# A linear-attention layer on one core: the sums over a head's features taken feature-major

**Trace summary.** How to read it: one execution, slowest core, us unless ns; L and a number is a source line. 1 busy time by engine, 2 the same in 40 slices (tenths; PEclk the granted TensorE clock), 3 DMA queues, 4 the chain that set the end, 5 groups by cost and what they waited for, 6 DMA issues and landing times. The chain is left out here.

```text
span 1208.7 us, 22148 instructions
## 1 busy us (share of the span) xinstructions
PE 1007.9 (83%) x6500; PEld 838.5 (69%) x6501; DVE 911.0 (75%) x2482; ACT 664.3 (55%) x1669; POOL 600.5 (50%) x654
## 2 busy tenths in 40 slices
PE   5988796279999769999999999999820999999940
PEld 4984475234444359999999999999720888888930
DVE  2777785579997644687888898898563788888858
ACT  1367312989994354666666576664320666666620
POOL 1130001557883222356767677776573366666640
PEclk9998898589999968999988899998655999999975
DMA  7000343033332140000001000000014222222239
GB/s 190 2 3 3 88 139 88 6 119 118 119 114 106 36 107 1 1 8 26 26 26 38 27 28 30 26 30 26 25 50 136 83 87 88 86 89 86 74 133 317
DMA packets 71759, 84.14 MB, mean 70 GB/s; under 512 B 17958, under 2 KB 59617, under 8 KB 69492
## 3 DMA queue, kind: packets, MB, share of 16 engines
q1 hardware_dynamic: 52340, 60.60, 16.4%
q0 software_dynamic: 8704, 18.11, 4.1%
q10 hardware_dynamic: 10624, 4.33, 1.3%
HBM read 59.33 MB, written 23.67 MB: 69 GB/s over the span
## 5 line engine op out<-in xcount | busy, mean ns | idle before, releaser
L1897 POOL DMA_INDIRECT parts<-yw,dest x144 | 141.5, 983 | 107.7 <-ACT yw L1940 72.8
L1163 POOL DMA_INDIRECT rows_of<-pay,posu x128 | 137.4, 1073 | 80.2 <-DVE pay L1526 41.0
L1153 POOL TENSOR_TENSOR kv<-qk,v 128x1024 f32<-128x1024 f32 x64 | 126.1, 1984 | 74.9 <-DVE qk L1378 70.5
L1622 PE MATMUL ps<-con,kv 128*128 128x128 f32 x1024 | 143.2, 299 | 2.0 <-POOL kv L1153 2.0
L945 PE MATMUL ps<-masked,ew 128*128 128x512 f32 x256 | 133.2, 625 | 9.2 <-DVE masked L884 8.2
L2056 PE MATMUL ps<-x_t,w1c 128*128 128x256 f32 x576 | 138.1, 383 | 0.8 <-issue 0.7
L1622 PEld LDWEIGHTS ps<-con,kv 128*128 128x128 f32 x1024 | 135.6, 213 | 2.2 <-issue 2.2
L1636 PEld LDWEIGHTS ps<-con,qc 128*128 128x128 f32 x1024 | 123.0, 197 | 0.0
L1636 PE MATMUL ps<-con,qc 128*128 128x16 f32 x1024 | 122.0, 261 | 0.0
L2056 PEld LDWEIGHTS ps<-x_t,w1c 128*128 128x128 f32 x576 | 104.9, 192 | 13.2 <-issue 1.1
L1355 DVE TENSOR_TENSOR qc<-ps,qk 128x1024 f32<-128x1024 f32 x64 | 77.8, 1215 | 45.5 <-PE ps L1622 45.2
(11 more groups left out here) (313 smaller groups left out, 2452.1 us busy)
## 6 DMA issues: line engine op xcount, KB each, us to landing
wide<-hot_dram SPq DMA_DIRECT2D x16, 1024.0 KB, 4.7
xt<-rows_of SPq DMA_DIRECT2D x72, 132.0 KB, 2.1
toep<-taps_dram SPq DMA_DIRECT2D x16, 512.0 KB, 4.0
part<-parts SPq DMA_DIRECT2D x16, 512.0 KB, 7.1
out_dram<-x_tok ACTq DMA_DIRECT2D x16, 256.0 KB, 5.7
rows<-rows_dram SPq DMA_DIRECT2D x16, 192.0 KB, 3.1
parts<-yw,dest POOLq DMA_INDIRECT x144, 2.2
rows<-rows_dram SPq DMA_DIRECT2D x16, 128.0 KB, 4.5
```

Of the source, the lines that this page charges most:

```text
L1153: nc.gpsimd.tensor_tensor(kv[g % KB][:, :, :].rearrange("p e (h d) -> p e h d", h=H), k_in, v_in, ALU.mult).then_inc(s["kv"], 1)
L1163: nc.gpsimd.indirect_dma_start(rows_of, bass.IndirectOffsetOnAxis(ap=posu[w % 2][:, slot, t:t + 1], axis=0), pay[w % PB][:, t, :], None).t ...
L1622: last = nc.tensor.matmul(cum(g)[:, e, :], kv[g % KB][:, e, :], k("upto"), start=True, stop=True)
L1897: nc.gpsimd.indirect_dma_start(parts, bass.IndirectOffsetOnAxis(ap=dest[:, u, c:c + 1], axis=0), yw[u][:, c, :], None).then_inc(s_out[u], 16)
```

**Starting point.**

| | before |
|---|---|
| median of 3 runs | 1212.35 us |
| the profiled execution | 1210.48 us, span 1208.7 us |
| TensorE busy | 1007.9 us (83%), 6500 instructions |
| VectorE busy | 911.0 us (75%) |
| ScalarE busy | 664.3 us (55%) |
| GpSimd busy | 600.5 us (50%) |
| mean granted TensorE clock | 0.888 |
| first to last start of the products of `reduced` (L1636) | 452.2 to 865.8 us |

**Task.**

```python
h = _layernorm(x, axis=-1) * (1 + ca) + sa
q, k, v = h @ Wq.T + bq, h @ Wk.T + bk, h @ Wv.T + bv      # split in heads of d = 8
q, k = softplus(q), softplus(k)
kv  = cumsum(k[:, :, :, None] * v[:, :, None, :], axis=1)  # over tokens
k1  = cumsum(k, axis=1)
num = einsum('zsD,zsDe->zse', q, kv)                       # sum over the head's 8 features D
den = sum(q * k1, axis=-1, keepdims=True)
x   = x + ga * ((num / den) @ Wo.T + bo)
t   = rmsnorm(layernorm(x) * (1 + cb) + sb) * norm_scale
top_v, top_i = top_k(t @ gate_w + gate_b, 2)               # experts: w1, swiglu, w2, b2
x   = x + gb * (h + moe(t))
```

**Change tried.** The sums over a head's features change their operands: 0/1 selectors of 32 columns (low_heads puts the 16 heads into the lower 16 columns, high_heads into the upper 16) are stationary, and qc, 128 tokens, is streamed. Each product writes 32 partitions, two features e for 16 heads, and the eight of a chunk go to four partition groups, in the order 0, 1, 2, 3 and again. The numerators are then feature-major, with (e, head) on the partitions. The denominators are built in the same way, in three partition groups; their reciprocals are spread over the features by one product per chunk (`spread`) and copied by ScalarE (rb); `divided` multiplies by them and writes the operand of Wo directly. The transposes in `attended` and the copy with bv go; Wo and bv are loaded in the order (e, head), and Wo times bv is added to the output bias once. Places in the accumulator banks, waits and the order of some steps change with it. In the last stage the bias b2 is one product of 256 columns per tile, not two of 128.

```diff
+            low_heads = sb("low_heads", [P, 2 * H], scope=sc)
+            high_heads = sb("high_heads", [P, 2 * H], scope=sc)
+            spread_of = sb("spread_of", [P, C, P], scope=sc)
...
-            rden = sb("rden", [P, C, H], scope=sc)
-            att = sb("att", [P, C, D], scope=sc)
+            rden = sb("rden", [P, P], scope=sc)
+            rb = sb("rb", [P, C * P], scope=sc)
+            bvo = sb("bvo", [P, 1], scope=sc)
...
-            LOGIT, DEN, X_TURN, STATE = 5, 5, 5, 5
-            WO, PAY_TURN, RANK = 6, 6, 6
-            ATT_TURN, BACK, K1 = 7, 7, 7
+            LOGIT, DEN, X_TURN, STATE, RANK = 5, 5, 5, 5, 5
+            WO, SPREAD, PAY_TURN = 6, 6, 6
+            BACK, K1 = 7, 7
...
+            RANK0 = (C - 1) * VE * H
+            TOTAL0 = RANK0 + max(len(r) for r in ROUTED) * C * E
+            GROUPS = P // (2 * H)
+            DP = 2 * H * (C - 1)
...
-                        sp.dma_start(bv[:, :], a["bqkv"][QK:3 * D].rearrange("(p o) -> p o", o=1)).then_inc(s["weights"], 16)
+                        by_slot = a["bqkv"][QK:3 * D].rearrange("(h e) -> h e", e=HD)
+                        for e in range(HD):
+                            sp.dma_start(bv[e * H:(e + 1) * H, :], by_slot[:, e:e + 1]).then_inc(s["slots"], 16)
...
+                    wo_by_slot = a["Wo_t"].rearrange("(h e) d -> h e d", e=HD)
+                    for e in range(HD):
+                        sp.dma_start(wo[e * H:(e + 1) * H, :], wo_by_slot[:, e, :]).then_inc(s["slots"], 16)
...
+                    nc.gpsimd.memset(low_heads[:, H:2 * H], 0.0)
+                    nc.gpsimd.memset(high_heads[:, 0:H], 0.0)
+                    nc.gpsimd.tensor_copy(low_heads[:, 0:H], k("head_of"))
+                    nc.gpsimd.tensor_copy(high_heads[:, H:2 * H], k("head_of"))
+                    for c in range(C):
+                        at = 2 * H * (c - 1) if c else H
+                        last = nc.gpsimd.tensor_copy(spread_of[:, c, :].rearrange("p (e h) -> p e h", h=H), ident[:, at:at + H].unsqueeze(1).to_broadcast([P, HD, H]))
+                    last.then_inc(s["heads"], 1)
...
-                    def attended(w):
-                        if exists(w):
-                            need(act, "att_ps", w + 1)
-                            need(act, "wo", w)
-                            nc.scalar.activation(g_t[:, :], ps[:, ATT_TURN, :], ACT.Identity, bias=bv[:, :]).then_inc(s["att_t"], 1)
+                    def spread(w):
+                        if exists(w):
+                            need(act, "spread_ps", w + 1)
+                            need(act, "att", w)
+                            nc.scalar.activation(rb[:, :], ps[:, SPREAD, :], ACT.Copy).then_inc(s["spread"], 1)
 
                     def projected(w):
...
+                    def folded():
+                        need(dve, "fold_ps", 1)
+                        nc.vector.tensor_copy(bvo[:, :], ps[:, NUM, 0:1]).then_inc(s["fold"], 1)
+                        need(dve, "fold", 1)
+                        nc.vector.scalar_tensor_tensor(mod_t[:, GA_BO, :], mod_t[:, GA1, :], bvo[:, :], mod_t[:, GA_BO, :], ALU.mult, ALU.add).then_inc(s["folded"], 1)
+
                     def divided(w):
                         if exists(w):
                             need(dve, "red", C * (w + 1))
-                            need(dve, "rden", w + 1)
-                            need(dve, "att_ps", w)
-                            nc.vector.tensor_tensor(att[:, :, :].rearrange("p c (h e) -> p c h e", h=H),
-                                                    ps[:, NUM, :].rearrange("p (c e h) -> p c h e", c=C, e=HD),
-                                                    rden[:, :, :].unsqueeze(3).to_broadcast([P, C, H, HD]), ALU.mult).then_inc(s["att"], 1)
+                            need(dve, "spread", w + 1)
+                            need(dve, "wo", w)
+                            nc.vector.tensor_tensor(g_t[:, :], ps[:, NUM, :], rb[:, :], ALU.mult).then_inc(s["att"], 1)
 
...
-                            need(dve, "att", w)
-                            nc.vector.reciprocal(rden[:, :, :].rearrange("p c h -> p (c h)"), ps[:, DEN, DEN0:DEN0 + C * H]).then_inc(s["rden"], 1)
+                            need(dve, "spread_ps", w)
+                            nc.vector.reciprocal(rden[0:DP, :], ps[0:DP, DEN, DEN0:DEN0 + P]).then_inc(s["rden"], 1)
...
+                    def fold():
+                        nc.tensor.matmul(ps[:, NUM, 0:1], wo[:, :], bv[:, :], start=True, stop=True).then_inc(s["fold_ps"], 1)
...
-                                nc.tensor.matmul(num(c), qk[w % 2][:, 0, c * P:(c + 1) * P], skv[w % 2][:, c - 1, 0:HD, :].rearrange("p e h -> p (e h)"),
-                                                 start=True, stop=False)
+                                nc.tensor.matmul(ps[:, NUM, c * P:(c + 1) * P], skv[w % 2][:, c - 1, 0:HD, :].rearrange("p e h -> p (e h)"),
+                                                 qk[w % 2][:, 0, c * P:(c + 1) * P], start=True, stop=False)
                             need(pe, "qc", g + 1)
-                            for e in range(HD):
-                                last = nc.tensor.matmul(num(c)[:, e * H:(e + 1) * H], qc[g % 2][:, e, :], k("head_of"), start=(c == 0),
-                                                        stop=(c == 0 or e == HD - 1))
+                            for half, chosen_heads in enumerate((low_heads, high_heads)):
+                                for j in range(GROUPS):
+                                    last = nc.tensor.matmul(ps[2 * H * j:2 * H * (j + 1), NUM, c * P:(c + 1) * P], chosen_heads[:, :], qc[g % 2][:, 2 * j + half, :],
+                                                            start=(c == 0 and half == 0), stop=(half == 1))
                             last.then_inc(s["red"], 1)
...
-                    def attended(w):
-                        if exists(w):
-                            need(pe, "v", min(w + 3, B))
-                            if w + 2 >= B:
-                                need(pe, "qd", B)
-                                need(pe, "x3", w)
-                            need(pe, "att", w + 1)
-                            for c in range(C):
-                                last = nc.tensor.transpose(ps[:, ATT_TURN, c * P:(c + 1) * P], att[:, c, :], ident)
-                            last.then_inc(s["att_ps"], 1)
...
+                            heads_bank(w)
                             need(pe, "skv", (C - 2) * (w + 1))
                             need(pe, "qd", w + 1)
-                            for c in range(C):
-                                to = ps[:, DEN, DEN0 + c * H:DEN0 + (c + 1) * H]
-                                if c:
-                                    nc.tensor.matmul(to, qk[w % 2][:, 0, c * P:(c + 1) * P], skv[w % 2][:, c - 1, HD, :], start=True, stop=False)
-                                last = nc.tensor.matmul(to, qd[:, c * P:(c + 1) * P], k("head_of"), start=(c == 0), stop=True)
+                            for c in range(1, C):
+                                nc.tensor.matmul(ps[2 * H * (c - 1):2 * H * c, DEN, DEN0:DEN0 + P], low_heads[:, :], qd[:, c * P:(c + 1) * P], start=True, stop=False)
+                            for c in range(1, C):
+                                nc.tensor.matmul(ps[2 * H * (c - 1):2 * H * c, DEN, DEN0:DEN0 + P], high_heads[:, :], qd[:, 0:P], start=False, stop=False)
+                            for c in range(1, C):
+                                last = nc.tensor.matmul(ps[2 * H * (c - 1):2 * H * c - H, DEN, DEN0:DEN0 + P], skv[w % 2][:, c - 1, HD, :],
+                                                        qk[w % 2][:, 0, c * P:(c + 1) * P], start=False, stop=True)
                             last.then_inc(s["den"], 1)
 
+                    def spread(w):
+                        if exists(w):
+                            need(pe, "relu", upto_b(w + 2))
+                            need(pe, "wo_t", upto_b(w))
+                            need(pe, "pay_t", upto_b(w - 2))
+                            need(pe, "rden", w + 1)
+                            for c in range(C):
+                                last = nc.tensor.matmul(ps[:, SPREAD, c * P:(c + 1) * P],
+                                                        spread_of[0:DP, c, :], rden[0:DP, :], start=True, stop=True)
+                            last.then_inc(s["spread_ps"], 1)
+
                     def projected(w):
                         if exists(w):
-                            need(pe, "relu", min(w + 3, B))
-                            if w + 2 >= B:
-                                need(pe, "pay_t", w - 1)
-                            need(pe, "att_t", w + 1)
+                            need(pe, "relu", upto_b(w + 3))
+                            need(pe, "pay_t", upto_b(w - 1))
+                            need(pe, "spread", upto_b(w + 1))
+                            need(pe, "att", w + 1)
```

(123 more changed lines are left out.)

27 lines of the change are left out of this document (11 added, 16 removed).

**Effect.** The edit cost 1.4% of the run time.

The changed kernel takes 1227.35 us (median of 10 runs, 1222.69 to 1229.14), the kernel before in the same comparison 1208.09 us. The ratio is 1.0144, 95% interval 1.0119 to 1.0168: 19 us slower, where 52 us less had been forecast.

A forecast was written before the change was run, and what follows sets the result against it. The prediction took TensorE, busy 80 of 80 us, to bound the attention stage, with VectorE next. It counted 46 us less there and 6 in the last stage: 1212 minus 52, 1160 us, range 1130 to 1205.

The forecast's parts named there:

- the four groups run side by side: Sums over a head's features: four grouped products at once, perhaps 0.8 us a chunk instead of 1.9, 70 us saved.
- The strongest counter-case of the prediction: Sums over a head's features: groups not side by side, 2.6 us a chunk, about 1247 us; chance of slower 0.13.
- The other two terms on TensorE: Attention stage: denominators as nine small grouped products, 10 us less; spreading products about equal to the dropped transposes' 11.1 us.
- The last stage: Last stage: bias products (31.5 us) halved in number, twice as wide, about 10 us off TensorE, 6 counted.
- the one from TensorE's work to the sequence's time: Attention stage: of 80 us saved on TensorE, 46 us reach the end, a sequence taking 23 us instead of 25.9.
- The floor of 21.9 us a sequence: Attention stage: VectorE, at 67.6 of 80 us, keeps its work and needs 21.9 us a sequence, some of it waiting.
- such an operation of 2.26 us: VectorE in the attention stage: a 4-element operation of 2.26 us, taken to show waiting booked as work.

**Why the prediction was wrong.**

**The forecast 1160 us was 67 us too low; the change made the kernel slower by 19 us (1227.35 against 1208.09).** The main cause of the loss is a step that the prediction did not weigh at all: the change also moves the squares of h on ScalarE from ahead of the scaling of the projected rows and the logarithm to behind them. GpSimd takes the root of their mean, and behind that root, in its fixed order, stands a product of k and v (kv) whose sum over tokens TensorE has to take next. TensorE stood 81.5 us waiting for kv, against 2.0 us before. With that one step put back and all the rest of the change kept the kernel took 1199.06 us, 28.3 us less. In the kernel before, that one step moved alone cost 123 us (1330.68).

**That the four groups run side by side was right.** The sums over the heads took 56.7 us instead of 122.0, 0.89 us for the eight products of a chunk where 0.8 had been estimated. The Trainium skill, "TensorEngine Tiling (Array Packing)", Key Properties, says that tiles operate independently and can load weights and multiply in parallel. The trace agrees: 128 columns streamed into groups of 32 took 55 ns an instruction (56.7 us by 1024), against 150 ns (153.3 us by 1024) on the full array. In the timeline at the high clock eight instructions started within 0.24 us, 30 ns each, against 16 within 1.78 us, 111 ns each, on the full array: nearly four times as fast. The strongest counter-case of the prediction, groups one after another at 2.6 us a chunk and 1247 us in all, did not come about; the loss had another source. The other two terms on TensorE were off, to the good side together: the denominators went from 46.3 to 19.2 us where 10 us less had been counted, and the spreading took 19.7 us where the 11.1 us of the transposes had been put.

**The last stage was right too.** One wide bias product instead of two narrow ones took 19.6 us instead of 31.5, and the stage took 218.9 us instead of 224.8, 5.9 less; 6 had been counted. All five traces with the change have 218.7 to 219.0 us, all three without it 224.8 to 225.1.

**The step that failed is the one from TensorE's work to the sequence's time.** The prediction took TensorE for the limit, since it was busy for 80 of 80 us, and VectorE's 67.6 us as the next, and gave a sequence 23 us. It became 27.3 us (25.9 before), and 25.4 us with the squares put back. The next limit was no engine's busy time. It was a loop over four engines: the last sums over the heads, division and routing on VectorE, three scatters, the root and kv on GpSimd, which waits there for the squares of ScalarE, and the sums over tokens again. In the kernel before, kv was ready 12.9 to 14.9 us after the last sums over the heads, and only 2.0 us on average (0.1 to 5.5) before TensorE began to use it. Anything that TensorE saved on that stretch beyond this slack had to be waited for. In one pair of sequences TensorE came there after 12.0 us instead of 17.9 (1.8 of these were a spell of low clock), and kv after 18.7 us instead of 14.4. With the squares put back it was still 16.5 us in one sequence, 3.4 us later than TensorE needed it. A busy share of 100% hides such a loop: it shows as no wait at all as long as it is a little shorter.

**Slow clock behind the waits.** After a pause of 6.7 us the granted clock of TensorE was 0.50, 1.2 GHz, for the next 4 us, and the next sums over tokens took 3.78 us instead of 1.95. The kernel before has such spells as well: of its 64 sums over tokens 8 took over 3 us, of those after the change 17, and all the slow ones together cost 17.9 and 28.3 us beyond 1.95 us each. Over the stretch from 640 to 720 us the clock was 0.83 against 0.93. With the squares put back they still cost 23.4 us, in a kernel faster than the one before, so the clock adds to the waits and is not the cause of the loss.

**What is left between 1199 us and the forecast.** Two runs tell. When, with the squares put back, the four spreading products were moved out of the loop as well, into TensorE's pause, the ratio to the kernel before fell from 0.9931 to 0.9856, 9 us for 1.0 us a sequence (by the medians, 1193.93 against 1199.06, it is 5.1 us): the loop still sets a part of the time. When, with the squares put back, kv was made ahead of the scatters, the wait for kv fell from 47.9 to 20.6 us and the time only to 1197.15 us (ratio 0.9887), no clear gain, with VectorE busy for 77.5 of 80 us. The floor of 21.9 us a sequence that the prediction took for VectorE was no floor of its own work, and no fixed number: in that last run an operation on 128x4 numbers, 0.156 us at best, took 5.82 us, from 0.03 us behind the start of three kv products of GpSimd to 0.04 us behind their end. The prediction had seen such an operation of 2.26 us on average and rightly called it waiting booked as work; it ends with GpSimd's products, and it grows where these stand closer together. It also stands in the loop, between the division and the scatters: 2.73 of the 14.4 us from the last sums over the heads to kv in the kernel before, 2.85 of the 18.7 us after the change. The Trainium skill, "SBUF — State Buffer", section "SBUF: two separate sides", says that VectorE's operations of some kinds (in a mode with two ports, or with two inputs in SBUF) and GpSimd's take a shared pair of ports as an exclusive lock, and that whichever starts first has it for its whole instruction while the other is blocked. The trace agrees that VectorE's operation ended only with GpSimd's, by the two times just given; but it was held over three instructions of GpSimd, not one, and no run tried whether the lock is the reason. How the 39 us between 1199 and 1160 us divide between the loop and these holds stays open. So does what the other steps that the change moved on TensorE (the product with Wo, the turning and the states earlier) are worth: none was tried alone.

**A side term left out.** The beginning of the attention stage became 3.6 us longer (32.3 us instead of 28.7 from its first turning product to its first sum over the heads); Wo and bv now come in 16 small loads and GpSimd first builds the selectors. Which of them costs it was not tried.

**What to carry to other kernels.**

An engine that is busy all the time hides loops that are only a little shorter than its work. Before counting what a faster engine brings, take one pass of the timeline and measure how early each thing it needs arrives; do it for several passes, since here this slack went from 0.1 to 5.5 us (2.0 on average) of 25.9, and what is saved beyond it is waited for unless the loop is shortened too. And read a diff for its order on the engines that are not the limit: here one line moved on ScalarE, busy for 51 of 80 us, cost 28.3 us and turned a gain of 9 us into a loss of 19, though TensorE's sums over the heads had become 65 us shorter.

**What the runs showed of the hardware that had not been expected.**

- Four products with 32 stationary columns and 128 streamed float32 columns, sent to four partition groups, run side by side: 55 ns an instruction (56.7 us by 1024), against 150 ns for 128 streamed columns on the full array (153.3 us) and 119 ns for the products of the kernel before, with 16 streamed columns and qc loaded as the stationary operand each time (122.0 us). At a granted clock of 1.00 the grouped ones started 30 ns apart, the full ones 111 ns.
- An operation of VectorE on 4 numbers per partition can be held for as long as GpSimd's products last: 5.82 us for three, 3.21 us in the run with the squares ahead while two were running, and 0.156 us at its shortest. Not every operation is held: beside the two kv products from 625.45 us on after the change, the division (128x512 numbers, one input in the accumulator banks) took its usual 0.68 us from 625.94 us, and the operation on 4 numbers 2.85 us from 626.53 us, until 0.03 us behind their end.
- GpSimd's root step too was stretched: its first operation on 128x4 numbers had a median of 0.28 us before, 1.09 us after the change and 0.47 us with the squares put back. After the change its 1.23 us from 639.91 us ended 0.06 us behind an operation of VectorE on 128x1024 numbers (1.21 us from 639.87 us).
